# Undivided value products, scores ahead of maxima, and later reciprocals in a three-stage attention kernel

**Profiler page.** How to read it: one execution, slowest core, us unless ns; L and a number is a source line. 1 busy time by engine, 2 the same in 40 slices (tenths; PEclk the granted TensorE clock), 3 DMA queues, 4 the chain that set the end, 5 groups by cost and what they waited for, 6 DMA issues and landing times.

```text
span 2783.3 us, 63358 instructions
## 1 busy us (share of the span) xinstructions
PE 2417.9 (87%) x25036; PEld 940.3 (34%) x25036; DVE 1936.5 (70%) x3144; ACT 2036.3 (73%) x3822; POOL 870.1 (31%) x1101
## 2 busy tenths in 40 slices
PE   2249999998999999999999999999999998998924
PEld 1013332532432543343333333332232432532524
DVE  2438888588678578568778788888887587587100
ACT  1038888888887887678778777788887887887811
POOL 2016461451361251323433312213141043043061
PEclk9569999999998999999999999999999999999957
DMA  3423322721522533533333332301102402402315
GB/s 111 150 78 93 110 53 75 239 57 47 134 73 63 167 99 125 157 120 123 102 113 123 106 110 70 100 14 48 48 14 77 110 14 71 126 20 69 110 42 137
DMA packets 232930, 257.43 MB, mean 92 GB/s; under 512 B 24829, under 2 KB 188989, under 8 KB 227993
## 3 DMA queue, kind: packets, MB, share of 16 engines
q1 hardware_dynamic: 221368, 244.98, 29.9%
q0 software_dynamic: 11264, 8.40, 1.7%
HBM read 189.54 MB, written 76.15 MB: 95 GB/s over the span
## 4 chain that ended last, share of the span: by engine, by line
PE 60%; DVE 14%; ACT 8%; issue 6%; SPq 4%; POOL 3%; DMA 3%; another core or an unknown queue 1%; POOLq 0%; ACTq 0%; DVEq 0%
PE psum L945 20%; PE psum L866 12%; DVE maxes L1247 11%; PE psum L907 10%; ACT probs L1123 4%; PE psum L928 4%; PE psum L1071 4%; PE psum L888 2%; PE psum L987 2%; PE psum L1060 2%; ACT L1123 2%; DVE biased L1252 1%; SPq L549 1%; SPq L545 1%; DMA neg_max<-neg_parts 1%
## 5 line engine op out<-in xcount | busy, mean ns | idle before, releaser
L1123 ACT ACTIVATE probs<-psum 128x512 f32<-128x512 f32 x3072 | 1658.4, 599 | 382.8 <-PE psum L907 204.2
L1247 DVE TENSOR_REDUCE maxes<-psum 128x2 f32<-128x1024 f32 x1216 | 1435.3, 1219 | 512.9 <-PE psum L866 475.7
L945 PE MATMUL psum<-probs,v_ones 128*9 128x256 f32 (+1 forms) x11520 | 949.8, 402 | 0.1
L907 PE MATMUL psum<-q_staged,k_staged 51*128 51x512 bf16 (+1 forms) x3072 | 660.8, 385 | 138.3 <-DMA q_staged<-neg_max 63.2
L866 PE MATMUL psum<-k_staged,q_staged 48*128 48x512 bf16 x3072 | 613.8, 396 | 88.3 <-DVE maxes L1247 42.1
L1252 DVE CUSTOM_DVE_ANT_0 biased<-psum,strips 128x512 bf16<-128x512 f32 x640 | 413.0, 687 | 126.9 <-PE psum L866 110.8
L690 POOL CAST neg_parts<-neg_row_max 16x128 bf16<-16x128 f32 x96 | 26.8, 280 | 1430.1 <-ACT neg_row_max L1148 1430.1
L866 PEld LDWEIGHTS psum<-k_staged,q_staged 48*128 48x128 bf16 x3072 | 148.0, 93 | 722.0 <-issue 322.7
L907 PEld LDWEIGHTS psum<-q_staged,k_staged 51*128 51x128 bf16 (+1 forms) x3072 | 258.9, 95 | 312.9 <-ACT probs L1123 143.5
L945 PEld LDWEIGHTS psum<-probs,v_ones 128*9 128x9 f32 x11520 | 171.2, 88 | 393.9 <-issue 277.2
L928 PE MATMUL psum<-near,ident_b 64*64 64x256 bf16 (+4 forms) x3840 | 149.2, 251 | 0.0
(11 more groups left out here) (139 smaller groups left out, 1604.6 us busy)
## 6 DMA issues: line engine op xcount, KB each, us to landing
m_w<-in_w SPq DMA_DIRECT2D x240, 256.0 KB
near<-bias_near SPq DMA_DIRECT2D x16, 1920.0 KB, 9.5
q_staged<-q_parts SPq DMA_DIRECT2D x96, 192.0 KB
k_staged<-k_parts SPq DMA_DIRECT2D x96, 192.0 KB
strips<-bias_strips SPq DMA_DIRECT2D x16, 1152.0 KB, 5.2
q_parts<-p_part SPq DMA_DIRECT2D x24, 384.0 KB
k_parts<-p_part SPq DMA_DIRECT2D x24, 384.0 KB
bias_cuts<-bias_window SPq DMA_DIRECT2D x4, 1920.0 KB
```

The lines of the kernel that those rows point to most:

```text
L907: mm_ = pe.matmul(bank[:, :], k.kst[p][rows_, j // 2, kt * P:(kt + 1) * P], k.qst[p][rows_, j // 2, half * HALF:(half + 1) * HALF], start= ...
L945: last = pe.matmul(heads_bank[32 * j:32 * j + VC, columns], k.v[:, batch_of(u) * KT + kt, u % QUADS * 4 + j, :], probs[:, step % 3 * 4 + j ...
L1123: act.activation(probs[:, step % 3 * 4 + e % 4, :], bank[:, :], ACT.Exp).then_inc(taken, 1)
L1247: dve.reduce_max(maxes[u % 2][:, half, 2 * i:2 * i + 2, t, chunk], slot, AX.X).then_inc(drained, 1)
```

**Timings so far.**

- time, median of 3 runs: 2787.07 us (2783.69 to 2791.53)
- profiled execution: time, span: 2785.11 us, 2783.3 us
- TensorE (PE) busy: 2417.9 us, 87%
- ScalarE (ACT) busy: 2036.3 us, 73%
- VectorE (DVE) busy: 1936.5 us, 70%
- exponentials, L1123 ACT: 3072, mean 599 ns each
- maxima of a pair, L1247 DVE: 1216, mean 1219 ns each
- value products, L945 PE: 11520 instructions, 949.8 us busy
- chain that ended last: PE 60%, DVE 14%, ACT 8%, issue 6%
- largest lines of that chain: L945 20%, L866 12%, DVE L1247 11%, L907 10%

**Computes.**

```python
x = x + 0.5 * _ffn(_layernorm(x), ...)
x = x + _attn(_layernorm(x), w_qkv, w_proj, b_proj, rel_bias_table)
x = x + 0.5 * _ffn(_layernorm(x), ...)

# the attention in each of them, for each batch entry b and head h
scores = jnp.einsum('bhqd,bhkd->bhqk', q, k) * scale      # + bias in the middle stage
attn = jax.nn.softmax(scores, axis=-1)
out = jnp.einsum('bhqk,bhkd->bhqd', attn, v)
```

**Modification.** The value products of a step are one group of 512 columns, two steps later, in the first half of a step. In each half the scores (and the bias near the diagonal) are issued before the maximum pair. The reciprocals of the softmax sums and the multiplication by them (`dve_heads`, `pool_heads`) come two steps later than before.

```diff
@@ pool_between
-            if since == -6:
+            if since == -4:
                 pool_heads(pool, n, b, h)
@@ values
-    def pe_pv(pe, step, part_):
+    def pe_pv(pe, step):
         u, t = divmod(step, UNIT_STEPS)
-        kt, columns = t % KT, slice(part_ * HALF // 2, (part_ + 1) * HALF // 2)
-        if kt == 0:
-            columns = slice(0, HALF)
-            if step:
-                pe.wait_ge(heads_sb, step // KT)
+        kt = t % KT
         pe.wait_ge(taken, seat["exp", u, 4 * t + 3] + 1)
+        if kt == 0 and step:
+            pe.wait_ge(heads_sb, step // KT)
         for j in range(4):
-            last = pe.matmul(heads_bank[32 * j:32 * j + VC, columns],
-                             k.v[:, batch_of(u) * KT + kt, u % QUADS * 4 + j, :], probs[:, step % 3 * 4 + j, columns],
-                             start=kt == 0, stop=kt == KT - 1 and part_ == 1)
-        if part_ == 1:
-            last.then_inc(pv, 1)
-
-    def pe_values(pe, step, i):
-        if i == 0 and 2 <= step <= STEPS + 1:
-            pe_pv(pe, step - 2, 1)
-        if i == 1 and 1 <= step <= STEPS and (step - 1) % KT:
-            pe_pv(pe, step - 1, 0)
+            last = pe.matmul(heads_bank[32 * j:32 * j + VC, :], k.v[:, batch_of(u) * KT + kt, u % QUADS * 4 + j, :],
+                             probs[:, step % 3 * 4 + j, :], start=kt == 0, stop=kt == KT - 1)
+        last.then_inc(pv, 1)
@@ pe_step
         for i in range(2):
-            pe_next_max(pe, u, t, i)
             for s in range(2):
                 pe_score(pe, u, e + 2 * i + s, columns is not None)
             if columns:
                 pe_near(pe, u, e + 2 * i)
-            pe_values(pe, u * UNIT_STEPS + t, i)
+            pe_next_max(pe, u, t, i)
+            if i == 0 and u * UNIT_STEPS + t >= 2:
+                pe_pv(pe, u * UNIT_STEPS + t - 2)
@@ dve_between
-            if step == output_step(n, b, h) - 7:
+            if step == output_step(n, b, h) - 5:
                 dve_heads(dve, n, b, h)
@@ the loop of TensorE
                 if u < UNITS:
                     pe_step(pe, u, t)
-                else:
-                    for i in range(2):
-                        pe_values(pe, step, i)
+                elif step < STEPS + 2:
+                    pe_pv(pe, step - 2)
```

**Predicted.** The prediction took a closed loop through the exponentials' banks, some 2.6 us a step against about 2.4, as the bound; plus 100 us outer, plus 100 middle, minus 70 hidden, net about +125, gave 2910 us, range 2825 to 2975.

**After the run.** Run time went up by 5.1%.

The kernel after takes 2929.06 us (median; 2925.69 to 2934.89) against 2787.43 us before (2783.69 to 2793.66): a ratio of 1.0507, 95% interval 1.0495 to 1.0519. It is 142 us slower; 2910 us was forecast.

The account below looks back on a forecast made before the run.

Parts of the forecast that it names:

- the loop would take about 2.6 us a step: Plain steps: second score, maximum pair, 512-column block, next score and exponential form a closed loop, 2.53 us, some 2.6 with release.
- the undivided group frees 0.12 us of TensorE per step: Value products on TensorE: one undivided group takes 0.98 us where two took 1.10, freeing 0.12 us per step.
- A loss of 0.2 us a step in the outer stages and 0.4 in the middle one: Some 512 outer steps lose 0.2 us each (100 us), the middle stage's 256 about 0.4 each (100 us).
- some 250 steps with experts or projections hide most of the loss: Steps with experts or projections in them, some 250, hide most of their loss: minus 70 us.
- the prediction charged 100 and 100: Losses charged by stage: 100 us for the outer stages' steps and 100 us for the middle stage's.
- moving the scores ahead of the maxima changes only order: In each half of a step, issuing scores before maxima changes only order; no time was charged for it.
- the reciprocals move off no wait: Reciprocals of the softmax sums, issued later, move off no wait that was seen; no time was charged.
- The strongest way to the other side: TensorE's own time bounds the steps: 672 steps times 0.12 us saves 80 us, 2707 us; faster given 0.09.

**Why the forecast of a slowdown held, and what was mis-sized in it.**

The main cause: a step's four exponentials go through three banks, so the second score of a step can start only when the third exponential of the step before has freed its bank. TensorE takes its work in order, so all that stands between that score and the next score pair adds to a loop from one third exponential to the next. Before the change these were a maximum pair and 256 columns of value products (0.55 us); the change put all 512 columns there (0.98 us). The chain of the kernel after shows the loop closed: 0.39 for the score, 0.22 for the pair, 0.98 for the group, 0.37 for the next scores, 0.59 for the exponential and 0.05, 2.59 us a step in the outer stages, where the median was 2.18 before. The time rose by 142 us, to 2929.06 us; 2910 us was forecast.

Three runs show that it is the length of this stretch. With the undivided group alone, and scores and maxima in the old order, the kernel took 2914.12 us, 1.0441 (1.0418 to 1.0464) times before. With the whole change but the first half's maximum pair moved to the step's end, out of the stretch, it took 2797.90 us with the same instructions, 131 us less than the change. With the group shortened to 256 columns for six of eight key tiles, where it stands in the change (which leaves out three eighths of the value products), it took 2775.32 us.

The prediction, point by point:

- That the loop would take about 2.6 us a step: right, 2.59. It could be read from the kernel before, where every eighth step already had a group of 512 columns, with 0.52 us of ScalarE idle behind it; after the change it is 0.53 us in plain steps.
- That the undivided group frees 0.12 us of TensorE per step: right in size (two groups took 1.10 us, one takes 0.97 to 0.98) and worth nothing, since TensorE then waits for the bank: in plain steps of the last stage the second score's weights wait 0.75 us for an exponential and its matmul 0.25. The Trainium skill, Perfetto Trace Analysis, section Optimizing Tensor Performance, says that larger matmuls are more efficient than smaller ones, when possible. The trace agrees for TensorE's own busy time, 949.8 us of value products before and 815.5 after, and the kernel is 142 us slower: the efficiency of an engine that waits does not set the time.
- A loss of 0.2 us a step in the outer stages and 0.4 in the middle one: right in size. The outer stages' plain steps lost 0.26 us each, from a mean of 2.52 to 2.78 (66.3 us over 251), the middle stage's 0.50 where bias products are done and 0.29 where not.
- That some 250 steps with experts or projections hide most of the loss, a term of minus 70 us: wrong. By the starts of the exponentials these 255 steps lost too, 62.3 us in all, 0.24 us each, as if that work, which is done at a step's end, left the loop to be passed as in any other step. What gave time back was missing from the sum: every eighth step, the one with the head transposes, had 768 columns of value products before the change and has 512 now. These 96 steps became 47.2 us shorter, and 45.1 us with the undivided group alone, but 4.4 us with the order alone. The steps right behind them lost 57.4 us, 0.60 each, so the two together lost 10.2 us. By stages, the outer two lost 76.6 us together and the middle one 71.5, where the prediction charged 100 and 100. Its terms add up to +130 us (it says about +125). That this came near the measured 142 is in part luck: charges that were some 52 us too high met a deduction of 70 us for steps that in fact lost time.
- That moving the scores ahead of the maxima changes only order: nearly right for the outer stages and wrong for the middle one. With the order alone changed the kernel took 2821.61 us, 1.0118 (1.0093 to 1.0144) times before, and 26.5 us of the loss lie in the middle stage, where a half with bias products went from 1.51 to 1.60 us of TensorE without any wait: a maximum pair takes 0.23 us ahead of scores and 0.32 ahead of value products. The Trainium skill, TensorEngine Tiling (Array Packing), section Key Properties, says that a change of the tiling mode, and not just of the tile, drains the engine. The trace fits that: maxima and scores are both laid out as two row tiles, the value products as four column tiles, and the old order put maxima beside scores. That a drain is what takes the 0.09 us was not tried by itself.
- That the reciprocals move off no wait: right; with them alone two steps later the kernel took 2786.88 us, 0.9988 (0.9973 to 1.0004) times before.

The strongest way to the other side, that TensorE's own time bounds the steps and the kernel gains 80 us, is refuted by the maxima moved to the end: an unchanged amount of work on TensorE, 131 us less than the change.

What stays open: a fourth bank for the exponentials, which by this account would cut the loop by itself, was not tried; this kernel has all eight banks of PSUM in use. Putting the group between the first and the second score does not avoid such a loop: there the kernel took 2943.75 us, with a loop of 2.37 us through the second exponential in some plain steps of the outer stages (their median was 2.57 us), and in the middle stage both scores' bias products waited behind the group.

**What to carry to other kernels.**

When two engines pass work through few buffers, follow one buffer around: from its release through all that stands in order on the other engine to its next release. A longer instruction group that saves its engine time still costs if it stands in that loop; keep that stretch short, and put independent work where the engine waits anyway. A pattern that the change would put everywhere often stands somewhere in the old trace already, and its rows give the price.

**What was not expected of the hardware.**

The same pair of maximum matmuls holds TensorE for 0.22 to 0.23 us when score matmuls follow and for 0.32 us when value products follow, so here the neighbour of the pair was worth 0.09 us: 1.51 against 1.60 us for a half of the middle stage with the same instructions. The time of a pair taken out of a loop hangs on its place too: moving it to the step's end took 0.32 us off a middle step with bias products and 0.22 off the loop of an outer one.
